# Layer 2 of a cross network for two chunks at once, its sums and activation for four chunks on 128 partitions

## The chip, the cores and the metric

The kernel runs on one core of one Trainium2 chip. The metric is the device time of one launch in microseconds; lower is better. All data are fp32.

## The reference

A recommendation model: 32 embedding rows per sample, a compressed interaction network (CIN) of three layers on them, then a tower of three dense layers.

```python
e = jnp.stack([tbl_0[ids[:, 0]], ..., tbl_31[ids[:, 31]]], axis=1)      # (512, 32, 32)
# _cin(e, (W0, W1, W2), (b0, b1, b2)):
h = x
for i, (W, b) in enumerate(zip(Ws, bs)):
    z = jnp.einsum('bhd,bmd,ohm->bod', h, x, W.reshape(O, H, F))
    z = jax.nn.relu(z + b[None, :, None])
    if i < n_layers - 1:
        h, direct = (z[:, :half, :], z[:, half:, :])
    else:
        direct = z
    directs.append(direct)
z = jnp.sum(jnp.concatenate(directs, axis=1), axis=-1)                  # (512, 129)
h = jnp.concatenate([z, dense_ctx], axis=1)                             # (512, 145)
h = jnp.maximum(h @ W_top1 + b_top1, 0.0)                               # 512
h = jnp.maximum(h @ W_top2 + b_top2, 0.0)                               # 256
y = h @ W_top3
```

Layers 0 and 1 have 128 outputs. Layer 2 has a single one: `W2` is (1, 64 x 32), so its einsum is q = W2^T h1 (32 values for each sample and position), then the product q x and the sum over 32 fields, then the bias and ReLU, then the sum over 32 positions. This is the part that changes.

## The kernel before

The 512 samples are cut into 16 chunks of 32 samples, so a chunk has 32 x 32 = 1024 columns (sample, position) for each field. Four chunks make a group. Every engine has its own program, and semaphores tie them together. Each program has the same frame: stages 0 and 1 written out, a loop of three turns over stages r = 2 to 5 of a group, and stages 14 and 15 written out. Stage n works on layer 1 of chunk n and on layer 0 of chunk n + 1.

In a stage:

- VectorE forms products of 128 x 2048: two `prod` for layer 0 of the next chunk (L558, `x` times `xs_lo`), and for layer 1 four times i = 0 to 3 the three operations `raw` (L611), `prod` (L558) and `part_lo` (L634). Behind the first `raw` come `parts` (L588, for layer 0's last term), the reduction of `direct` to `feat` (L641) and that of `z2` to `z2sum` (L658). Behind the third `prod` comes `qprod` (L652), which is q times `xq`.
- ScalarE rounds each `raw` to `part_hi` (L408), copies layer 0 out of PSUM as `hid` (L422) and layer 1 as `direct` (L451) and `h1` (L456), and copies the sum of layer 2 out as `z2` (L465), with bias and ReLU.
- TensorE multiplies the products with the weights, which are held in SBUF: L693 for `prod` (fp32, each matmul two records in the trace), L702 for the split parts, L729 for `parts`. Layer 2 is two small pieces between them: `layer2_q` (L741) after the products of i = 1, for the chunk before, and `layer2_sum` (L752) after those of i = 3.
- GpSimd gathers the embedding rows. SyncE stores them field by field to `x_fields` in memory and loads them back, shifted and repeated: `x4`, `xs_lo`, `xs_hi`, `xq16` and `xq`. SyncE's queue is in order; each `wait_apart` in it holds what stands behind.

`h1` of a chunk lies on partitions 64 to 127. `layer2_q` has four matmuls (64 rows, 32 columns, 256 positions), one for each quarter of the chunk, which write the four column tiles of the one PSUM bank `q_ps`. After `qprod` on 128 partitions (quarter, field) `layer2_sum` is one matmul with `ones`, which leaves 4 rows of 256. So `z2`, `z2sum` and the rows of `feat_small` use 4 partitions. The reduction `z2sum` for chunk c is made two stages later.

The tower works on columns `TB[0]` = 0 to 447 inside stage 15 and on the last 64 behind it. `tower1` (L758, L762) adds two matmuls for each of four tiles of 128 outputs: 128 rows of `feat`, and 20 rows of `feat_small` (4 of z2, 16 dense). `tower2` is L802, `tower3` L812. PSUM bank `more_ps` is used by the tower alone.

Of the kernel before, what the change touches and what calls it, by code (L numbers as in the profile page):

```python
# [58 lines left out]
def build(nc, table, ids, first_row, dense_t, w0a, w0b, w16, w1, w2, bias_cin, b2, wt1a, wt1b, bt1,  # L59
# [4 lines left out]
    with ExitStack() as ctx:  # L64
# [73 lines left out]
        ones = sb("ones", [P, 4])  # L138
        mask = sb("mask", [4, 4, NBQ])
# [3 lines left out]
        more_ps = ps("more_ps", [P, 512])  # L143
        q_ps = ps("q_ps", [P, 512])
# [47 lines left out]
        s_spread = sem("z2sum_spread")  # L192
        s_m1 = sem("tower1_ready")
# [66 lines left out]
        def stages(eng, stage):  # L260
# [39 lines left out]
        def _(sp):  # L300
# [38 lines left out]
            def spread(g, k):  # L339
# [52 lines left out]
        def _(act):  # L392
# [53 lines left out]
            def copy_z1(g, r):  # L446
# [6 lines left out]
                if after(g, r)[0]:  # L453

                    act.wait_ge(s_q, c)
                nc.scalar.activation(h1[H:P, :], z[H:P, :], ACT.Relu, bias=bias_sb[H:P, 1:2]).then_inc(s_z1e, 1)  # L456

            def copy_z2(g, r):

                c = KC * g + r  # L460
                act.wait_ge(s_s, c + 1)
                if not (isinstance(g, int) and g == 0 and r == 0):

                    act.wait_ge(s_z2s, c)
                nc.scalar.activation(z2[:], s_ps[0:4, 0:Q4], ACT.Relu,  # L465
                                     bias=b2_sb[:, 0:1]).then_inc(s_z2, 1)
# [14 lines left out]
            def stage(g, r):  # L481
# [13 lines left out]
                if before:  # L495
                    copy_z2(g, r - 1)
# [14 lines left out]
            copy_z2(NG - 1, KC - 1)  # L511
# [9 lines left out]
        def _(dve):  # L521
# [69 lines left out]
            def layer1(g, r, i):  # L591
# [25 lines left out]
                if i == 0 and next1:  # L617
                    parts_16(g, r + 1)
                    if before:
                        sum_direct(g, r - 1)  # L620
                        if not (isinstance(g, int) and g == 0 and r == 1):
                            sum_z2(g, r - 2)
                pair(pairs1(g, r, i), ring1(g, r, i), hid[:, s, 0, :], xs)
                if i == 1 and not next1:
                    sum_z2(g, r - 2)
                    spread_z2(0)
                    sum_direct(g, r - 1)
                if before and i == 2:
                    layer2(g, r - 1)
# [14 lines left out]
            def layer2(g, r):  # L644

                c = KC * g + r
                dve.wait_ge(s_q, c + 1)
                dve.wait_ge(s_xq[r % KC], 64 * (g + r // KC + 1))
                if not (isinstance(g, int) and g == 0 and r == 0):

                    dve.wait_ge(s_s, c)
                dve.tensor_tensor(qprod[:], q_ps[:, 0:Q4], xq[:, r % KC, :], ALU.mult).then_inc(s_qp, 1)  # L652

            def sum_z2(g, r):

                c = KC * g + r
                dve.wait_ge(s_z2, c + 1)
# [237 lines left out]
```

## Time and profile before

| | |
|---|---|
| three runs | 626.16, 623.62, 625.17 us |
| median | 625.17 us |
| span of the profiled execution | 621.6 us, 3.6 below the median of the runs |
| TensorE busy | 579.0 us (93%) |
| VectorE busy | 534.8 us (86%) |
| ScalarE busy | 295.0 us (47%) |
| GpSimd busy | 324.6 us (52%) |

The span goes from the first to the last instruction of the profiled execution; its own time is not told beside that, so the span stands for it and the runs lie 2.0 to 4.6 us above. In the trace PE is TensorE's matmuls, PEld its weight loads, DVE VectorE, ACT ScalarE, SP SyncE. Successive instructions of an engine overlap a little in their records, so from one start to the next counts, not the sum of the durations.

### The profile page before, as it was taken

The numbers are of one execution on the slowest core, as the hardware profiler recorded it, in microseconds if no ns is written. First come the engines' busy times: TensorE is split into PE (matmuls) and PEld (weight loads), VectorE is DVE, ScalarE is ACT, GpSimd is POOL, SyncE is SP. The second block draws the span as 40 slices with busy tenths as digits, with TensorE's granted clock in tenths as the row PEclk, the third lists the DMA queues.
The fourth block names the chain that finished last, engine by engine and source line by source line (L and its number), as shares of the span: only waits on it lengthen the run. The fifth ranks groups of instructions, "written<-read, shape, count | busy, mean of one in ns | idle before, by whom it ended". The sixth has DMA issues, their size and how long they took to land.

```text
span 621.6 us, 6234 instructions
## 1 busy us (share of the span) xinstructions
PE 579.0 (93%) x1888; PEld 318.9 (51%) x1888; DVE 534.8 (86%) x317; ACT 295.0 (47%) x255; POOL 324.6 (52%) x135
## 2 busy tenths in 40 slices
PE   0068999999999999999999999999999999999998
PEld 0023555556555555555555555555555555555456
DVE  1327999999999999999999999999999999999920
ACT  0034637372644637472735546373727456365222
POOL 5773888894999989888787969600000000000000
PEclk9997999999999999999999999999999999999997
DMA  6879795939496885949494967859393958606000
GB/s 183 187 170 210 161 209 114 208 100 199 99 206 128 177 171 134 209 95 202 102 204 94 206 139 163 183 122 200 91 207 86 202 104 187 135 0 136 0 0 1
DMA packets 39102, 88.93 MB, mean 143 GB/s; under 512 B 9226, under 2 KB 19850, under 8 KB 39086
## 3 DMA queue, kind: packets, MB, share of 16 engines
q1 hardware_dynamic: 32816, 83.98, 63.5%
q0 software_dynamic: 4096, 2.11, 1.9%
q10 hardware_dynamic: 2174, 2.65, 1.4%
q8 instruction: 8, 0.13, 0.1%
q14 instruction: 8, 0.07, 0.0%
HBM read 84.51 MB, written 4.20 MB: 143 GB/s over the span
## 4 chain that ended last, share of the span: by engine, by line
PE 86%; DMA 3%; POOL 2%; DVE 2%; SPq 2%; ACT 2%; issue 1%; DVEq 0%
PE z_ps L693 49%; PE z_ps L702 29%; POOL gathered L280 2%; PE z_ps L729 2%; PE q_ps L741 1%; DMA xq<-x_fields 1%; DMA gathered<-in_table,rows_sb 1%; PE z0b_ps L752 1%; PE z_ps L802 1%; SPq L336 1%; DVE raw L611 1%; DVE prod L558 1%; ACT hid L422 1%; ACT part_hi L408 1%; SPq L330 1%
## 5 line engine op out<-in xcount | busy, mean ns | idle before, releaser
L693 PE MATMUL z_ps<-prod,w_sb 128*128 128x512 f32 x752 | 338.4, 596 | 31.3 <-DVE prod L558 31.3
L280 POOL DMA_INDIRECT gathered<-in_table,rows_now x96 | 274.8, 2863 | 41.9 <-issue 27.4
L693 PEld LDWEIGHTS z_ps<-prod,w_sb 128*128 128x128 f32 x752 | 142.0, 191 | 188.0 <-issue 182.2
L408 ACT ACTIVATE part_hi<-raw 128x1536 fp32r<-128x1536 f32 (+1 forms) x64 | 115.6, 1807 | 82.7 <-DVE raw L611 82.3
L634 DVE TENSOR_TENSOR part_lo<-raw,part_hi 128x1536 fp32r<-128x1536 f32 (+1 forms) x64 | 137.5, 2148 | 8.5 <-ACT part_hi L408 8.5
L422 ACT ACTIVATE hid<-z_ps,bias_sb 32x1024 f32<-32x1024 f32 (+1 forms) x90 | 99.6, 1107 | 56.5 <-PE z_ps L729 55.4
L702 PE MATMUL z_ps<-part_hi,w_hi 128*128 128x512 f32 x240 | 93.8, 466 | 0.0
L558 DVE TENSOR_TENSOR prod<-x,xs_lo 128x2048 f32<-128x2048 f32 x32 | 72.0, 2286 | 21.9 <-DMA xs_lo<-x_fields 21.9
L702 PE MATMUL z_ps<-part_hi,w_lo 128*128 128x512 f32 x240 | 76.9, 396 | 0.0
L702 PE MATMUL z_ps<-part_lo,w_hi 128*128 128x512 f32 x240 | 76.8, 396 | 0.0
L611 DVE TENSOR_TENSOR raw<-hid,xs_lo 128x2048 f32<-128x2048 f32 x32 | 73.0, 2280 | 0.0
L558 DVE TENSOR_TENSOR prod<-hid,xs_hi 128x2048 f32<-128x2048 f32 x32 | 73.0, 2280 | 0.0
L611 DVE TENSOR_TENSOR raw<-hid,xs_hi 128x2048 f32<-128x2048 f32 x32 | 73.0, 2280 | 0.0
L558 DVE TENSOR_TENSOR prod<-hid,xs_lo 128x2048 f32<-128x2048 f32 x32 | 72.8, 2274 | 0.0
L702 PEld LDWEIGHTS z_ps<-part_hi,w_hi 128*128 128x128 f32 x240 | 42.9, 188 | 34.1 <-issue 28.7
L702 PEld LDWEIGHTS z_ps<-part_hi,w_lo 128*128 128x128 f32 x240 | 45.3, 189 | 10.9
L702 PEld LDWEIGHTS z_ps<-part_lo,w_hi 128*128 128x128 f32 x240 | 45.1, 188 | 11.1
L465 ACT ACTIVATE z<-z0b_ps,b_sb 4x256 f32<-4x256 f32 x16 | 7.5, 466 | 74.5 <-PE z0b_ps L752 74.5
L280 POOL DMA_INDIRECT gathered<-in_table,rows_sb x32 | 33.3, 1042 | 13.8 <-issue 9.1
L451 ACT ACTIVATE direct<-z_ps,bias_sb 64x1024 f32<-64x1024 f32 x16 | 17.8, 1110 | 43.5 <-PE z_ps L702 43.5
L292 POOL COPY rows_now<-rows_sb 128x32 int32 x3 | 16.3, 5417 | 18.9 <-DMA gathered<-in_table,rows_now 10.9
L641 DVE TENSOR_REDUCE feat<-direct 128x1024 f32 (+1 forms) x16 | 19.4, 1211 | 3.2 <-ACT direct L451 3.2
(62 smaller groups left out, 232.4 us busy)
## 6 DMA issues: line engine op xcount, KB each, us to landing
xs_hi<-x_fields SPq DMA_DIRECT2D x64, 512.0 KB, 8.8
xs_lo<-x_fields SPq DMA_DIRECT2D x56, 512.0 KB, 8.6
x<-x_fields SPq DMA_DIRECT2D x64, 128.0 KB, 2.7
x_fields<-gathered SPq DMA_DIRECT2D x32, 128.0 KB, 10.3
xs_lo<-x_fields SPq DMA_DIRECT2D x16, 256.0 KB, 6.8
xq<-x_fields SPq DMA_DIRECT2D x128, 32.0 KB, 9.0
gathered<-in_table,rows_now POOLq DMA_INDIRECT x96, 7.7
w_sb<-in_w ACTq DMA_DIRECT2D x1, 512.0 KB
```

Source lines behind the costliest of these rows:

```text
L280: pool.indirect_dma_start(out=gathered[:, k, i, :], out_offset=None, in_=table, in_offset=bass.IndirectOffsetOnAxis(ap=rows[:, i:i + 1], a ...
L292: pool.tensor_copy(rows_now[:], rows_sb[:, bass.ts(g, KC), :]).then_inc(s_rows_now, 1)
L408: nc.scalar.activation(flat(part_hi, i % SRING, i), flat(raw, i % RAWS, i), ACT.Copy).then_inc(s_part_hi, 1)
L422: return nc.scalar.activation(out, z[lo:lo + n, :], ACT.Relu, bias=bias_sb[lo:lo + n, 0:1])
L451: nc.scalar.activation(direct[0:H, r % 2, :], z[0:H, :], ACT.Relu, bias=bias_sb[0:H, 1:2]).then_inc(s_direct, 1)
L558: dve.tensor_tensor(prod[:, to, :, :], x0.unsqueeze(1).broadcast_to([P, 2, C]), x1, ALU.mult).then_inc(s_prod, 1)
L611: dve.tensor_tensor(raw[:, i % RAWS, :, :], hid[:, s, 1, :].unsqueeze(1).broadcast_to([P, 2, C]), xs, ALU.mult).then_inc(s_raw, 1)
L634: dve.tensor_tensor(flat(part_lo, i % SRING, i), flat(raw, i % RAWS, i), flat(part_hi, i % SRING, i), ALU.subtract).then_inc(s_part_lo, 1)
L641: dve.tensor_reduce(feat[:, bass.ts(c, NB)], direct[:, r % 2, :].rearrange("p (b d) -> p b d", d=D), AX.X, ALU.add).then_inc(s_dsum, 1)
L693: last = pe.matmul(out[:, half, :], weights[j], prod[:, at, j, HC * half:HC * half + HC], start=start and j == 0, stop=stop and j == 1)
L702: return pe.matmul(z1_banks(g, r)[:, half, :], w, p[:, at, j, HC * half:HC * half + HC], start=False, stop=ends)
L729: last = pe.matmul(z0_banks(g, r)[:, j // 2, Q4 * (j % 2):Q4 * (j % 2) + Q4], w[:, j, :], parts16[:], start=False, stop=w is w16_lo and j ...
```

## The change

Layer 2 handles a pair of chunks. The even chunk's `h1` stays on partitions 64 to 127, the odd one's goes to partitions 0 to 63, and `w2_sb` holds the weights on both halves. `layer2_q` now has eight matmuls, and `q_ps` two banks, one for each chunk of the pair; the second bank is also the tower's `more_ps`. `qprod` of a pair is one operation of 128 x 512. `layer2_sum` runs once in a group, with four matmuls onto the four column tiles (`ones` has 32 columns now), and for the last group in two halves. `z2`, `z2sum` and `feat_z2` use 128 partitions: one copy (L465 before) and one reduction (L658 before) for four chunks. `feat_z2` has 128 rows for the tower (`wt1z`, the z2 row of the weights repeated; a mask puts zeros where a row doesn't belong), and the 16 dense inputs are a matmul of their own with `wt1d`. SyncE loads `xq` of a slot when the pair that used it is done.

```diff
-        qprod = sb("qprod", [P, Q4])
-        z2 = sb("z2", [4, Q4])
-        z2sum = sb("z2sum", [4, NCH, NBQ])
+        qprod = sb("qprod", [P, KC, Q4])
+        z2 = sb("z2", [P, Q4])
+        z2sum = sb("z2sum", [P, NG, NBQ])
         feat = sb("feat", [P, B])
-        feat_small = sb("feat_small", [4 + NDENSE, B])
+        feat_z2 = sb("feat_z2", [P, B])
+        dense = sb("dense", [NDENSE, B])
...
-        more_ps = ps("more_ps", [P, 512])
-        q_ps = ps("q_ps", [P, 512])
+        q_ps = ps("q_ps", [P, 2, 512])
+        more_ps = q_ps[:, 1, :]
...
+        def pairs2(g, r):
+            return (KC // 2) * g + r // 2
...
-                    wait_apart(sp, s_qp, c - 3)
+                    wait_apart(sp, s_qp, pairs2(g, k - 2))
                 load_xq(c, k, 0, xq, s_xq)
...
-                nc.scalar.activation(h1[H:P, :], z[H:P, :], ACT.Relu, bias=bias_sb[H:P, 1:2]).then_inc(s_z1e, 1)
+                at = H if r % 2 == 0 else 0
+                nc.scalar.activation(h1[at:at + H, :], z[H:P, :], ACT.Relu, bias=bias_sb[H:P, 1:2]).then_inc(s_z1e, 1)
...
-                if before:
-                    copy_z2(g, r - 1)
+                if r == KC:
+                    copy_z2(g, 0, P)
...
+            dve.memset(feat_z2[:, KC * NB * (NG - 1):B], 0.0).then_inc(s_zero, 1)
...
-                        if not (isinstance(g, int) and g == 0 and r == 1):
-                            sum_z2(g, r - 2)
+                        if r == KC + 1:
+                            sum_z2(g, g, 0, P)
...
                 if i == 1 and not next1:
-                    sum_z2(g, r - 2)
-                    spread_z2(0)
+                    sum_z2(NG - 1, NG - 1, 0, H)
+                    spread_z2(0, P, 0, NG - 1, 0, KC)
+                    dve.wait_ge(s_spread, 1)
+                    spread_z2(0, H, NG - 1, NG, 0, 2)
                     sum_direct(g, r - 1)
-                if before and i == 2:
-                    layer2(g, r - 1)
+                if r % 2 == 0 and r > 0 and i == 2:
+                    layer2(g, r - 2)
...
-                dve.tensor_tensor(qprod[:], q_ps[:, 0:Q4], xq[:, r % KC, :], ALU.mult).then_inc(s_qp, 1)
+                dve.tensor_tensor(qprod[:, k:k + 2, :], q_ps[:, :, 0:Q4], xq[:, k:k + 2, :], ALU.mult).then_inc(s_qp, 1)
...
                 for j in range(4):
-                    last = pe.matmul(q_ps[F * j:F * j + F, 0:Q4], w2_sb[H:P, :], h1[H:P, Q4 * j:Q4 * j + Q4],
-                                     start=True, stop=True)
+                    for i, at in enumerate((H, 0)):
+                        last = pe.matmul(q_ps[F * j:F * j + F, i, 0:Q4], w2_sb[at:at + H, :],
+                                         h1[at:at + H, Q4 * j:Q4 * j + Q4], start=True, stop=True)
...
-                pe.matmul(s_ps[0:4, 0:Q4], ones[:], qprod[:], start=True, stop=True).then_inc(s_s, 1)
+                for k in ks:
+                    last = pe.matmul(s_ps[F * k:F * k + F, 0:Q4], ones[:], qprod[:, k, :], start=True, stop=True)
...
-                pe.wait_ge(s_spread, n + 1)
-                pe.matmul(bank1(n, i)[:, lo:hi], wt1b_sb[:, P * i:P * i + P], feat_small[:, lo:hi],
+                pe.matmul(bank1(n, i)[:, lo:hi], wt1d_sb[:, P * i:P * i + P], dense[:, lo:hi],
+                          start=False, stop=False)
+                pe.wait_ge(s_spread, n + 2)
+                pe.matmul(bank1(n, i)[:, lo:hi], wt1z_sb[:, P * i:P * i + P], feat_z2[:, lo:hi],
                           start=False, stop=True).then_inc(s_m1, 1)
...
-                    if i == 1 and before:
-                        layer2_q(g, r - 1)
-                    if i == 3 and before:
-                        layer2_sum(g, r - 1)
+                    if i == 1 and r % 2 == 0 and r > 0:
+                        layer2_q(g, r - 2)
+                    if i == 3 and r == KC:
+                        layer2_sum((KC // 2) * (g + 1), g, range(KC))
+                    if i == 3 and isinstance(g, int) and KC * g + r == NCH - 2:
+                        layer2_sum((KC // 2) * NG - 1, NG - 1, range(2))
```

How the instructions stand. TensorE, in the loop, stage r = 3, around the products of i = 3; before:

```order
L690 REGISTER_ALU
L693 MATMUL z_ps<-prod,w_sb 128x512 x4
L752 MATMUL z0b_ps<-qprod,ones 4x256
L705 REGISTER_ALU
L702 MATMUL z_ps<-part_hi,w_hi 128x512 x2
L702 MATMUL z_ps<-part_lo,w_hi 128x512 x2
```

The same place of the changed kernel, whose lines are some 16 higher:

```order
L706 REGISTER_ALU
L709 MATMUL z_ps<-prod,w_sb 128x512 x4
L721 REGISTER_ALU
L718 MATMUL z_ps<-part_hi,w_hi 128x512 x2
L718 MATMUL z_ps<-part_lo,w_hi 128x512 x2
```

The sum (L752, into `z0b_ps`, the bank of `s_ps`) has gone from this stage, as has q from its place behind i = 1. In stage r = 4 both stand, q with twice the matmuls (one row of eight) and the sum with four:

```order
L758 MATMUL q_ps<-h,w_sb 32x256 x8
L721 REGISTER_ALU
L718 MATMUL z_ps<-part_hi,w_hi 128x512 x2
L718 MATMUL z_ps<-part_lo,w_hi 128x512 x2
...
L769 MATMUL z0b_ps<-qprod,ones 32x256 x4
```

TensorE in stage 15, between the parts of i = 0 and those of i = 1; before:

```order
L702 MATMUL z_ps<-raw,w_odd 128x512
L758 MATMUL z_ps<-feat,wt1a_sb 128x448
L762 MATMUL z_ps<-feat_small,wt1b_sb 128x448
L758 MATMUL z_ps<-feat,wt1a_sb 128x448
L762 MATMUL z_ps<-feat_small,wt1b_sb 128x448
L693 MATMUL z_ps<-prod,w_sb 128x512 x4
L741 MATMUL q_ps<-h,w_sb 32x256 x4
```

and in the changed kernel:

```order
L718 MATMUL z_ps<-raw,w_odd 128x512
L776 MATMUL z_ps<-feat,wt1a_sb 128x448
L779 MATMUL z_ps<-dense,wt1d_sb 128x448
L783 MATMUL z_ps<-feat_z,wt1z_sb 128x448
L776 MATMUL z_ps<-feat,wt1a_sb 128x448
L779 MATMUL z_ps<-dense,wt1d_sb 128x448
L783 MATMUL z_ps<-feat_z,wt1z_sb 128x448
L709 MATMUL z_ps<-prod,w_sb 128x512 x4
L718 MATMUL z_ps<-part_hi,w_hi 128x512 x2
```

Each tower tile has a third matmul, and q is gone from stage 15 (the last pair's stands behind it). VectorE in a stage of the loop, from `parts` to the next `prod`; before:

```order
L588 SCALAR_TENSOR_TENSOR parts<-prod,signs,round 128x256
L641 ISA
L641 TENSOR_REDUCE feat<-direct 128x32
L658 ISA
L658 TENSOR_REDUCE z2sum<-z 4x8
L557 REGISTER_ALU
L558 TENSOR_TENSOR prod<-hid,xs_lo 128x2048
```

and in the changed kernel, in stages r = 2, 3 and 4:

```order
L601 SCALAR_TENSOR_TENSOR parts<-prod,signs,round 128x256
L656 ISA
L656 TENSOR_REDUCE feat<-direct 128x32
L570 REGISTER_ALU
L571 TENSOR_TENSOR prod<-hid,xs_lo 128x2048
```

The z2 reduction has gone from there and stands in r = 5 alone.

## Rows read from the trace of the kernel before

**Rows 1.** The page's head.

```profile
span 621.6 us, 6234 instructions
```

**Rows 2.** Busy time by stretch: stages 1 to 14, stage 15, the tail.

```profile
87.18:568.97 481.79, 481.79 (x1583) 265.89 (x1583) 462.42 (x267) 253.20 (x211) 264.18 (x86) 1.00 0.71 150
568.97:603.15 34.18, 34.18 (x106) 17.37 (x106) 23.65 (x15) 10.85 (x10) 0.00 (x0) 1.00 0.11 22
603.15:621.60 18.45, 15.78 (x74) 10.55 (x73) 2.26 (x4) 5.90 (x12) 0.00 (x0) 0.83 0.01 1
```

(A stretch and its length; busy us with counts of PE, PEld, DVE, ACT, POOL; granted clock, DMA share, GB/s.)

**Rows 3.** The chain of waits in one stage: start, us, what.

```profile
307.87 3.43 PE z_ps L693 x8
...
314.87 3.43 PE z_ps L693 x8
...
321.11 3.43 PE z_ps L693 x8
...
328.07 6.87 PE z_ps L693 x16
```

**Rows 4.** Timeline of VectorE: start, duration, instruction, idle time before and releaser.

```profile
302.14 2.27 DVE L611 TENSOR_TENSOR raw<-hid,xs_lo 128x2048 f32<-128x2048 f32 x1
...
313.97 2.29 DVE L634 TENSOR_TENSOR part_lo<-raw,part_hi 128x2048 fp32r<-128x2048 f32 x1 [0.41 <-ACT part_hi L408]
...
318.38 2.29 DVE L558 TENSOR_TENSOR prod<-hid,xs_hi 128x2048 f32<-128x2048 f32 x1
...
327.18 0.42 DVE L578 TENSOR_TENSOR prod<-xq 128x256 f32<-128x256 f32 x1
...
330.83 0.48 DVE L588 SCALAR_TENSOR_TENSOR parts<-prod,signs,round 128x256 fp32r<-128x256 f32 x1 [1.02 <-ACT round L399]
...
332.36 0.40 DVE L658 TENSOR_REDUCE z2sum<-z 4x256 f32 x1
332.69 2.27 DVE L558 TENSOR_TENSOR prod<-hid,xs_lo 128x2048 f32<-128x2048 f32 x1
...
347.56 0.41 DVE L652 TENSOR_TENSOR qprod<-q_ps,xq 128x256 f32<-128x256 f32 x1
...
352.78 2.28 DVE L558 TENSOR_TENSOR prod<-hid,xs_hi 128x2048 f32<-128x2048 f32 x1
```

**Rows 5.** Timeline of ScalarE in the same stage.

```profile
304.45 1.92 ACT L408 ACTIVATE part_hi<-raw 128x2048 fp32r<-128x2048 f32 x1 [0.62 <-DVE raw L611]
...
328.11 1.11 ACT L451 ACTIVATE direct<-z_ps,bias_sb 64x1024 f32<-64x1024 f32 x1 [2.53 <-PE z_ps L702]
```

**Rows 6.** Timeline of TensorE's weight loads, at the fourth layer-1 product.

```profile
320.72 0.42 PEld L693 LDWEIGHTS z_ps<-prod,w_sb 128*128 128x128 f32 x2
```

**Rows 7.** Timeline of TensorE at q and at the sum.

```profile
311.23 0.64 PE L741 MATMUL q_ps<-h,w_sb 64*32 64x256 f32 x8
...
324.48 0.59 PE L752 MATMUL z0b_ps<-qprod,ones 128*4 128x256 f32 x2
```

**Rows 8.** Groups by line and shape: count, busy us, mean ns, idle before.

```profile
L741 PE MATMUL q_ps<-h,w_sb 64*32 64x256 f32 x128 | 10.2, 388 | 0.2 <-ACT h L456 0.2
...
L652 DVE TENSOR_TENSOR qprod<-q_ps,xq 128x256 f32<-128x256 f32 x16 | 6.5, 408 | 1.0 <-PE q_ps L741 1.0
```

**Rows 9.** The chain of waits at the tower in stage 15.

```profile
577.06 0.95 PE z_ps L758 x2
```

**Rows 10.** Timeline of TensorE behind stage 15.

```profile
602.98 2.42 PE L802 MATMUL z_ps<-x,wt_sb 128*128 128x448 f32 x6
...
611.34 0.43 PE L758 MATMUL z0b_ps<-feat,wt1a_sb 128*128 128x64 f32 x2
...
612.06 0.43 PE L758 MATMUL z_ps<-feat,wt1a_sb 128*128 128x64 f32 x2
```

**Rows 11.** Timeline of VectorE at its first product.

```profile
27.96 2.29 DVE L558 TENSOR_TENSOR prod<-x,xs_lo 128x2048 f32<-128x2048 f32 x1 [9.34 <-DMA xs_lo<-x_fields]
```

**Rows 12.** Transfers into xq, from issue to landing.

```profile
DMA to landing us min/median/max: 8.4/9.0/10.9
```

More of the change, by code:

```diff
@@ L452, in copy_z1, with copy_z2 @@
                                      bias=bias_sb[0:H, 1:2]).then_inc(s_direct, 1)
[L453 to L466 removed]
+                if not (isinstance(g, int) and g == 0 and r < 2):
+                    act.wait_ge(s_q, pairs2(g, r))
+                at = H if r % 2 == 0 else 0
+                nc.scalar.activation(h1[at:at + H, :], z[H:P, :], ACT.Relu, bias=bias_sb[H:P, 1:2]).then_inc(s_z1e, 1)
+            def copy_z2(n, lo, hi):
+                act.wait_ge(s_s, n + 1)
+                if not isinstance(n, int) or n > 0:
+                    act.wait_ge(s_z2s, n)
+                nc.scalar.activation(z2[lo:hi, :], s_ps[lo:hi, 0:Q4], ACT.Relu,
+                                     bias=b2_sb[lo:hi, 0:1]).then_inc(s_z2, 1)
             def copy_tower(n, i, bank, dst, width, bias, ready, copied):
@@ L662, in spread_z2 @@
[L662 to L669 removed]
+                n = pairs2(g, r)
@@ new lines, in layer2, with sum_z2 @@
+                k = r % KC
+                dve.wait_ge(s_q, n + 1)
+                for i in range(k, k + 2):
+                    dve.wait_ge(s_xq[i], 64 * (g + r // KC + 1))
+                if k == 0 and not (isinstance(g, int) and g == 0):
+                    dve.wait_ge(s_s, g)
+                dve.tensor_tensor(qprod[:, k:k + 2, :], q_ps[:, :, 0:Q4], xq[:, k:k + 2, :], ALU.mult).then_inc(s_qp, 1)
+            def sum_z2(n, g, lo, hi):
+                dve.wait_ge(s_z2, n + 1)
+                dve.tensor_reduce(z2sum[lo:hi, bass.ds(g, 1), :].rearrange("p a b -> p (a b)"),
+                                  z2[lo:hi, :].rearrange("p (b d) -> p b d", d=D),
+                                  AX.X, ALU.add).then_inc(s_z2s, 1)
@@ new lines, in spread_z2 @@
+            def spread_z2(lo, hi, g0, g1, k0, k1):
+                dve.wait_ge(s_z2s, g1 + (1 if k0 else 0))
+                shape = [hi - lo, g1 - g0, 4 * (k1 - k0), NBQ]
+                at = slice(KC * NB * g0 + NB * k0, KC * NB * (g1 - 1) + NB * k1)
+                dve.tensor_tensor(feat_z2[lo:hi, at].rearrange("p (g j b) -> p g j b", g=g1 - g0, b=NBQ),
+                                  z2sum[lo:hi, g0:g1, :].unsqueeze(2).broadcast_to(shape),
+                                  mask[lo:hi, 4 * k0:4 * k1].unsqueeze(1).unsqueeze(3).broadcast_to(shape),
+                                  ALU.mult).then_inc(s_spread, 1)
@@ L817, in _ @@
             tower2(0, 0, range(0, 3))
-            layer2_q(NG - 1, KC - 1)
+            layer2_q(NG - 1, KC - 2)
             tower2(0, 0, range(3, 4))
             tower2(0, 1, range(0, 1))
-            layer2_sum(NG - 1, KC - 1)
+            layer2_sum((KC // 2) * NG, NG, range(2, KC))
             tower2(0, 1, range(1, 4))
```

77 lines of the change are left out of this document (32 added, 45 removed).

## The prediction

> **What bounds the kernel now.** I began with the span and the busy time of the engines by stretch. From 87.18 to 568.97 us TensorE is busy for 481.79 of 481.79 us, at a granted clock of 1.00; VectorE for 462.42, ScalarE for 253.20 [rows 1, 2]. These are the stages of chunks 1 to 14, so one stage takes 481.79 / 14 = 34.41 us. So TensorE is the bound, but VectorE is only 1.4 us a stage behind it, and the question is how soon it takes over.
>
> The chain of waits gives the price of layer 2 on TensorE. From one `prod` product to the next takes 321.11 - 314.87 = 6.24 us where nothing lies between, 314.87 - 307.87 = 7.00 us where `layer2_q` does, 328.07 - 321.11 = 6.96 us where `layer2_sum` does [rows 3]. So q costs 0.76 us and the sum 0.72 us. The bare stage is 34.41 - 0.76 - 0.72 = 32.93 us.
>
> Then VectorE's rows. It idles twice in a stage: 0.41 us before the third `part_lo` and 1.02 us before `parts` [rows 4].
> - The first wait closes a fixed chain: second `raw` on VectorE at 302.14, its rounding on ScalarE at 304.45 (ScalarE had idled 0.62 us for it), the hid and direct copies, the next rounding, then `part_lo` at 313.97. This is 11.83 us whatever VectorE does between [rows 4, 5].
> - The second closes a loop through TensorE. TensorE ends a stage at 328.07, ScalarE starts copying at 328.11, `parts` starts at 330.83 (2.76 us). From there to the end of the fourth layer-1 product is 352.78 + 2.28 - 330.83 = 24.23 us. TensorE's weight load for that product starts 0.05 us after its end (318.38 + 2.29 = 320.67, load at 320.72) and the stage ends 328.07 - 320.72 = 7.35 us later [rows 3, 4, 5, 6]. Sum: 2.76 + 24.23 + 0.05 + 7.35 = 34.39 us.
>
> So there are two rings of nearly the same length: TensorE's own work, 34.41 us, and this loop, 34.39 us. A cut helps only as far as both shrink.
>
> **The change, part by part.**
>
> *q for two chunks.* The eight matmul records of a q now take 0.64 us, where one lasts 0.388: two waves, each with four column tiles side by side, 0.64 - 0.39 = 0.25 us apart [rows 7, 8]. The new q has twice the tiles, on the other row half and the other bank. If row halves run side by side as column tiles do, it costs 0.76 us and eight more starts; eight starts and the streaming between lie in 0.25 us, so I count 0.03 us for them: 0.79 us. If they follow one another, two more waves make it 0.76 + 0.50 = 1.26 us. I take 0.79, since the nearest row is that of the column tiles. q is then run in stages 2, 4, ..., 14 and in the tail: 8 times instead of 15.
>
> The Trainium skill, page "TensorEngine Tiling (Array Packing)", sections "Tiling Modes" and "Restrictions and Gotchas", has eight independent tiles of 64x32, with the condition that different row tiles don't use the same PSUM bank at once. The change gives each half its bank, so by that page the low end holds; no row here shows two row halves at once.
>
> *The sum.* Four column tiles in place of one: 0.72 + 0.04 = 0.76 us, in stages 4, 8, 12, 14 and the tail. Cost of the wider tile from the same rows [rows 7].
>
> *VectorE.* The double qprod is at most 2 x 0.408 us [rows 8], 0.41 us more than now. It falls in the 11.83 us chain, whose end has 0.41 us to spare; so it costs nothing, and if that cover were short by 0.1 us it would be 0.1 us in seven stages. Stages without qprod gain nothing from it for the same reason. The z2 reduction is on the loop (332.36 to 332.69, 0.33 us [rows 4]); it stays only in stages 5, 9 and 13.
>
> *ScalarE.* z2 copies fall from 16 to 5, but ScalarE waits for TensorE behind them (2.53 us idle before the `direct` copy [rows 5]): nothing. The h1 copy to the other half keeps its shape and place, nothing.
>
> *New lengths.* The sum lies on the loop too (within the 7.35 us). Loop: 34.39 - 0.72 - 0.33 = 33.34 us with neither, 33.67 with the z2 reduction, 34.10 with the sum. TensorE: 32.93 bare, 33.72 with q, 34.48 with q and sum. VectorE alone, without its 1.02 us wait and the z2 reduction, would need 33.06. The longer one sets the stage:
> - 1, 3, 7, 11: 33.34 (loop)
> - 2, 6, 10: 33.72 (TensorE)
> - 4, 8, 12, 14: 34.48 (TensorE)
> - 5, 9, 13: 33.67 (loop)
>
> Sum 4 x 33.34 + 3 x 33.72 + 4 x 34.48 + 3 x 33.67 = 473.45 us, against 481.79: **-8.3 us**.
>
> *Stage 15* is all TensorE (34.18 of 34.18 us, VectorE 23.65 [rows 2]). It loses q and sum, -1.48. Each of four tower tiles gets a third matmul of 448 columns. One such matmul inside a run of the same kind takes 2 x 0.375 = 0.75 us (six records in 2.42 us, less the last record's end); one of the pair that alternates between 20 and 128 rows takes 0.95 [rows 9, 10]. The added one is a 16-row matmul between two of 128 rows, and the z2 one grows from 20 to 128 rows, so the number of alternations stays; I take 0.75, with 0.95 as the upper end. +3.0 us; net **+1.5 us**. The three small z2 operations that VectorE now does there instead of two are hidden by its 10 us of idle time.
>
> *Tail* (603.15 on): q and sum +0.07. Four more 64-column matmuls; a pair now takes 612.06 - 611.34 = 0.72 us [rows 10], so one is at most 0.36; without an alternation less, I take 0.25. **+1.1 us**, bounds 0 and 1.5. The granted clock here is 0.83 on average [rows 2], so when it falls can move the tail by about 1 us either way.
>
> *Start.* One more load and 0.25 MB. When VectorE has folded the weights it idles 9.34 us for `xs_lo` [rows 11]: nothing, until that cover is used up. The clearing of `feat_z2` lies in the same idle time.
>
> *SyncE.* For even chunks the `xq` load now waits for the qprod of the running stage (347.56 us [rows 4]) instead of an older one. Its end, four issues of 0.5 us each and at most 10.9 us to landing [rows 12] give about 361. It is needed one stage after 327.18 [rows 4], at 361.6, and the median of 9.0 leaves some 2.5 us. Behind it in the queue stands only `xs_hi`, which waits for a later product anyway. Nothing.
>
> Sum: -8.3 + 1.5 + 1.1 = **-5.7 us**. The profiled execution has a span of 621.6 us [rows 1] and would go to 615.9; the median of the runs is 3.6 us above that span, so 625.17 - 5.7 = **619.4 us**. What a measurement can tell from no change is about 0.5%, or 3.1 us.
>
> **Rivals.**
> - *Row halves follow one another.* For it: no row shows them side by side. Against: the column tiles do it. Price 0.47 us in seven stages bound by TensorE and in the tail, +3.8: 623.2 us.
> - *The loop is shorter than I read it.* The 0.05 us after the product may be chance, since the weight load also stands at its usual distance from the one before. Then TensorE alone counts: 14 x 32.93 + 7 x 0.79 + 4 x 0.76 = 469.6, -12.2, total 615.5 us.
> - *Another VectorE or ScalarE wait holds the stage at 34.4.* VectorE works 462.42 of 481.79 us, so it would need 1 us of a wait not seen now. Nothing is gained in the stages and the tower's 2.6 us remain: 627.8 us, within 0.5%.
> - *Slower: xq comes late.* In stages 3, 5, ..., 13 layer 0 of the next chunk ends with a product that reads `xq`; each us beyond the 2.5 us of cover is paid in all six. It turns the forecast into a loss of over 3.1 us from (5.7 + 3.1) / 6 + 2.5 = 4.0 us of extra lateness, 633 us at 4.8. Against: all landings lie between 8.4 and 10.9 us [rows 12].
>
> **How the numbers follow.** Forecast 0.62, its own range 617 to 621.5; row halves in turn 0.14; shorter loop 0.12; another wait 0.08; late xq 0.04. The range 615.5 to 623.5 takes in the row-half case and the short loop and leaves out the last two. Faster by over 0.5% (below 622.0): the forecast, the short loop and a little of the row-half case, 0.78. Within 0.5%: the rest of it and the other wait, 0.16. Slower: 0.06.
>
> **What would show it.** TensorE should show gaps before the fourth layer-1 product in odd stages, released by VectorE, of 0.4 to 0.7 us, and none in even ones; the q group of 16 records should last about 0.67 us (1.14 if the halves follow one another); the 1.02 us wait before `parts` should shrink in even stages but remain; stage pairs should run near 33.3 to 33.7 and 33.7 to 34.5 us. Stage 15 should be near 35.7 us. The prediction is wrong if TensorE still shows no gaps at all, if a wait for `xq` appears, or if odd stages stay at 34.4.

## The result and the profile after

| | before | after |
|---|---|---|
| median of 5 runs each, in turn | 625.17 us | 619.58 us |
| lowest to highest | 623.18 to 626.65 us | 617.45 to 620.13 us |
| ratio | | 0.9905, 95% interval 0.9882 to 0.9927 |
| span of the profiled execution | 621.6 us | 618.0 us (own time 619.77) |

The change takes 5.6 us away. The same three stretches as in [rows 2], then stages 2 to 5 one by one. The columns are those of [rows 2].

```profile
87.83:560.46 472.63, 471.09 (x1583) 264.92 (x1582) 458.90 (x250) 248.95 (x201) 164.83 (x86) 1.00 0.73 153
560.46:596.14 35.68, 35.68 (x105) 18.79 (x104) 23.00 (x14) 10.27 (x9) 0.00 (x0) 1.00 0.10 20
596.14:618.00 21.86, 19.17 (x93) 13.86 (x91) 2.55 (x4) 6.01 (x12) 0.00 (x0) 0.74 0.01 1
121.08:154.78 33.70, 33.70 (x120) 18.99 (x119) 33.39 (x20) 17.60 (x14) 26.23 (x14) 1.00 0.77 165
154.78:188.02 33.24, 33.16 (x104) 18.81 (x103) 31.87 (x17) 17.51 (x14) 15.61 (x8) 1.00 0.78 161
188.02:222.49 34.47, 34.47 (x128) 19.07 (x127) 34.16 (x21) 18.08 (x15) 15.91 (x8) 1.00 0.78 164
222.49:256.06 33.57, 33.17 (x104) 18.82 (x103) 31.43 (x17) 17.51 (x14) 16.57 (x9) 1.00 0.73 152
```

The stretches of [rows 2] are cut 0.17 us later than these, which begin where TensorE's first record of a stretch begins. Cut in the same way, the kernel before has for stages 1 to 14 and for the tail:

```profile
87.02:568.80 481.78, 481.78 (x1583) 265.89 (x1582) 462.41 (x267) 253.20 (x211) 264.33 (x86) 1.00 0.71 150
602.98:621.59 18.61, 15.95 (x75) 10.72 (x73) 2.26 (x4) 5.90 (x12) 0.00 (x0) 0.83 0.01 1
```

By stretch: the start is 87.83 - 87.02 = 0.81 us longer, stages 1 to 14 are 481.78 - 472.63 = 9.15 us shorter, stage 15 is 1.50 us longer (35.68 against 34.18), and the tail is 3.25 us longer (21.86 against 18.61), at a granted clock of 0.74 where it was 0.83. Together -3.6 us, the difference of the two spans.

The medians differ by 5.6 us. Most of the 2.0 us between the two differences comes from which executions were profiled. In the 40 later runs of the kernel before, a run's time lies 1.9 to 2.2 us above its own span. So its profiled execution, with a span of 621.6 us, took about 623.7 us, some 1.5 below the median; the one of the kernel after took 619.77, 0.2 above its median.

In the stages the reader sees three cases. Stage 2 (q) and stage 4 (q and sum) are all TensorE: 33.70 of 33.70 and 34.47 of 34.47 us. In stages 3 and 5 TensorE is idle for 0.1 to 0.4 us. The timeline of TensorE and of its weight loads shows the new q, the new sum, and the gap of stage 5:

```profile
138.81 0.66 PE L758 MATMUL q_ps<-h,w_sb 64*32 64x256 f32 x16
...
249.72 0.30 PEld L709 LDWEIGHTS z_ps<-prod,w_sb 128*128 128x128 f32 x2 [0.84 <-DVE prod L571]
...
557.01 0.63 PE L769 MATMUL z0b_ps<-qprod,ones 128*32 128x256 f32 x4
```

Sixteen records of q take 0.66 us, where eight took 0.64 [rows 7]: the row halves run side by side. The gap is at the fourth layer-1 product and is released by VectorE's `prod`. The timeline of VectorE in stage 5 has what stands ahead of it:

```profile
225.42 0.48 DVE L601 SCALAR_TENSOR_TENSOR parts<-prod,signs,round 128x256 fp32r<-128x256 f32 x1 [1.40 <-ACT round L406]
...
226.95 0.41 DVE L674 TENSOR_REDUCE z2sum<-z 128x256 f32 x1
227.28 2.28 DVE L571 TENSOR_TENSOR prod<-hid,xs_lo 128x2048 f32<-128x2048 f32 x1
...
242.98 2.29 DVE L649 TENSOR_TENSOR part_lo<-raw,part_hi 128x2048 fp32r<-128x2048 f32 x1 [0.74 <-ACT part_hi L415]
...
247.39 2.28 DVE L571 TENSOR_TENSOR prod<-hid,xs_hi 128x2048 f32<-128x2048 f32 x1
```

And the chain of waits of the same stage ends with that product and the work of TensorE behind it:

```profile
247.47 2.21 DVE prod L571
249.68 0.04 issue
249.73 3.70 PE z_ps L709 x8
253.43 2.80 PE z_ps L718 x12
256.23 0.86 PE z_ps L709 x2
```

TensorE's two pieces are 3.70 + 2.80 = 6.50 us, and the next stage begins at 256.23. Stage 3 has the same 6.50.

### The profile page after: what moved, and what is told of

Same layout as the page of the kernel before. It is cut to its first block, busy times and chain, and to the rows that moved or that the text cites. A ratio compares the mean times of both kernels' runs of the same rounds, so it can differ in the third digit from the quotient of the medians.

```text
span 618.0 us, 6218 instructions
## 1 busy us (share of the span) xinstructions
PE 572.2 (93%) x1904; PEld 322.1 (52%) x1904; DVE 531.0 (86%) x300; ACT 290.3 (47%) x244; POOL 225.7 (37%) x135
## 4 chain that ended last, share of the span: by engine, by line
PE 66%; DVE 11%; issue 8%; ACT 7%; DMA 3%; POOL 2%; SPq 2%; DVEq 0%; ACTq 0%
PE z_ps L709 37%; PE z_ps L718 21%; DVE raw L624 5%; DVE prod L571 5%; ACT part_hi L415 3%; ACT hid L429 3%; POOL gathered L287 2%; PE z_ps L745 2%; DMA gathered<-in_table,rows_sb 1%; DMA xq<-x_fields 1%; PE z_ps L825 1%; SPq L343 1%; PE q_ps L758 1%; PE z0b_ps L835 1%; SPq L337 1%
## 5 line engine op out<-in xcount | busy, mean ns | idle before, releaser
L287 POOL DMA_INDIRECT gathered<-in_table,rows_now x96 | 185.0, 1927 | 123.4 <-DMA x_fields<-gathered 94.0
L718 PE MATMUL z_ps<-part_hi,w_hi 128*128 128x512 f32 x240 | 99.0, 488 | 0.0
L718 PEld LDWEIGHTS z_ps<-part_hi,w_hi 128*128 128x128 f32 x240 | 44.4, 189 | 35.0 <-issue 29.6
L406 ACT ACTIVATE round<-prod 128x256 fp32r<-128x256 f32 x16 | 6.7, 417 | 31.6 <-DVE prod L591 31.3
L464 ACT ACTIVATE h<-z_ps,bias_sb 64x1024 f32<-64x1024 f32 x16 | 17.8, 1110 | 0.4
```

The costliest lines, as they stand in the source:

```text
L287: pool.indirect_dma_start(out=gathered[:, k, i, :], out_offset=None, in_=table, in_offset=bass.IndirectOffsetOnAxis(ap=rows[:, i:i + 1], a ...
L464: nc.scalar.activation(h1[at:at + H, :], z[H:P, :], ACT.Relu, bias=bias_sb[H:P, 1:2]).then_inc(s_z1e, 1)
L718: return pe.matmul(z1_banks(g, r)[:, half, :], w, p[:, at, j, HC * half:HC * half + HC], start=False, stop=ends)
```

## The experiments

Seven of the ten kernels are edits of the kernel after, one (experiment 7) an edit of the kernel before, and the last two join edits. The ratios are all to the kernel before, timed in the same series; kernels are compared with each other through them, with an uncertainty of 1.2 to 2 us, and by the stage lengths of their traces. From one kernel with the same code in a stage to the next these repeat to about 0.02 us, except in stage 1, which came out between 33.23 and 33.41 us.

### 1. q on one row half

Do the row halves run side by side? Here ScalarE writes both chunks' h1 to partitions 64 to 127, and all eight tiles use one row half; banks, counts and order stay. (To make room, a buffer used only at the start is laid over `qprod`.)

```diff
-        h1 = sb("h1", [P, C])
+        h1 = sb("h1", [P, 2, C])
...
-                nc.scalar.activation(h1[at:at + H, :], z[H:P, :], ACT.Relu, bias=bias_sb[H:P, 1:2]).then_inc(s_z1e, 1)
+                nc.scalar.activation(h1[H:P, r % 2, :], z[H:P, :], ACT.Relu, bias=bias_sb[H:P, 1:2]).then_inc(s_z1e, 1)
...
-                    for i, at in enumerate((H, 0)):
+                    for i, at in enumerate((H, H)):
```

> Both chunks of a pair leave their h1 on partitions 64 to 127 (two buffers), so the eight q matmuls use one row half; the banks stay two. Theory A (row halves run side by side in the changed kernel, and TensorE sets the even stages): a q group lasts about 1.1 to 1.2 us instead of 0.67, each even stage and the tail grow by 0.47 us, 8 x 0.47 = 3.8 us: about 623.4 us; odd stages stay at 33.25. Rival (the gain comes from fewer q groups alone, not from the halves): no longer than 0.1 us a group, 619.6 us.

Median 621.52 us; ratio 0.9948 (0.9929 to 0.9967), so 2.7 us above the kernel after. TensorE's timeline, then stages 2 and 3:

```profile
138.31 1.09 PE L757 MATMUL q_ps<-h,w_sb 64*32 64x256 f32 x16
```

```profile
120.59:154.72 34.13, 34.13 (x121) 19.27 (x120) 33.56 (x21) 17.61 (x14) 26.02 (x14) 1.00 0.80 166
154.72:187.97 33.25, 33.16 (x105) 18.81 (x104) 31.81 (x17) 17.52 (x14) 15.87 (x8) 1.00 0.75 160
```

The time was expected at about 623.4 us. The same sixteen records take 1.09 us in place of 0.66. All of it is paid in the even stages (34.13 against 33.70), nothing in the odd ones (33.25 against 33.24), and stages 1 to 14 sum to 475.61 us, 2.98 more. This is the first rival's world, made on purpose; the kernel after isn't in it. Of the gain in the stages a third hangs on the two row halves.

### 2. One more VectorE operation in the loop

If odd stages are set by the loop through VectorE, a 0.33 us operation there lengthens the odd ones and no even one. The kernel adds to stages 1 to 14 a reduction of the same shape, of data that nobody needs, where the z2 reduction stands.

```diff
+                        dve.tensor_reduce(spare_sum[:, bass.ds(KC * g + r, 1), :].rearrange("p a b -> p (a b)"),
+                                          w1_sb[:, 0:2, :].rearrange("p t (b d) -> p (t b) d", d=D),
+                                          AX.X, ALU.add)
```

> The changed kernel with one more reduction of 128 x 256 on VectorE (0.33 us from start to start) between parts and the next prod in every stage from 1 to 14; its result is used by nothing. Theory A (a loop through VectorE, ScalarE and the end of TensorE's stage sets stages 1, 3, 5, ..., TensorE sets 2, 4, 6, ...): odd stages grow by 0.33 us (33.25 to 33.58, 33.57 to 33.90), even ones stay at 33.70 and 34.46: +2.3 us, about 621.9 us. Rival B (TensorE alone is the bound): no change, 619.6 us. Rival C (VectorE is the bound everywhere): 14 x 0.33 = +4.6 us, 624.2 us.

Median 620.88 us; ratio 0.9951 (0.9934 to 0.9967), 2.9 us above after. Stages 1, 2 and 4:

```profile
87.28:120.87 33.59, 33.17 (x105) 18.82 (x104) 32.67 (x19) 17.53 (x14) 29.01 (x16) 1.00 0.78 164
120.87:154.56 33.69, 33.69 (x121) 18.99 (x120) 33.38 (x20) 17.61 (x14) 26.45 (x14) 1.00 0.78 162
...
188.14:222.60 34.46, 34.46 (x129) 19.07 (x128) 34.14 (x22) 18.06 (x15) 16.17 (x8) 1.00 0.78 163
```

Odd stages go from 33.25 to 33.59 us (those with a z2 reduction from 33.57 to 33.90), even ones stay at 33.69 and 34.46. The stages sum to 474.91 us, 2.28 more, which is seven times 0.33. TensorE has as much to do in both kernels, so TensorE sets the even stages and something through VectorE the odd ones. The rivals by which TensorE alone or VectorE everywhere counts fall here. That it is the loop and not VectorE's own work alone is shown by experiment 5.

### 3. q for each chunk again

This kernel keeps the two row halves and banks but runs one chunk's q in every stage.

```diff
-                    if i == 1 and r % 2 == 0 and r > 0:
-                        layer2_q(g, r - 2)
+                    if i == 1 and before:
+                        layer2_q(g, r - 1)
```

> The changed kernel with q undone: q once per chunk as before, four matmuls in each stage from 1 to 15, everything else as changed. Theory A (two rings): the 0.76 us of q fills the odd stages only up to TensorE's 33.69 us, where the loop had them at 33.25 or 33.57, so +0.44 in stages 1, 3, 7, 11, +0.12 in 5, 9, 13 and the full 0.76 in stage 15: +2.9 us, about 622.5 us. Rival B (TensorE alone): 8 x 0.76 less 0.03 each in the even stages, about +5.8 us, 625.4 us.

Median 620.84 us; ratio 0.9949 (0.9929 to 0.9969), 2.75 us above after. Stages 1, 4 and 15:

```profile
87.56:121.23 33.67, 33.67 (x112) 18.96 (x111) 32.74 (x19) 17.52 (x14) 29.10 (x16) 1.00 0.80 167
...
188.57:223.00 34.43, 34.43 (x120) 19.04 (x119) 33.68 (x20) 18.00 (x15) 15.86 (x8) 1.00 0.76 161
562.04:598.45 36.41, 36.41 (x112) 18.85 (x111) 23.00 (x14) 10.28 (x9) 0.00 (x0) 1.00 0.10 19
```

An odd stage rises only from 33.25 to 33.67 us, not by the whole 0.73 of a q, since TensorE had an idle gap there; stage 15, where it had none, rises by 0.73. Pairing the q is worth 1.85 us in stages 1 to 14 and 0.73 in stage 15. The rest of the gain in the stages, 481.79 - 474.48 = 7.3 us, comes from the sum and z2 for four chunks at once, nearly all of it from the sum, which TensorE no longer has in ten of the fourteen stages (34.41 against 33.67 us).

### 4. The dense rows in the same operand; and the dense operand padded to 128 rows

The tower has three matmuls a tile since z2's part fills 128 partitions and the dense features stand apart on 16. Two kernels ask what the third costs. In the first the dense rows and their weights stand on free partitions of z2's operand, and the third matmul is gone.

```diff
+            act.dma_start(feat_z2[4:4 + NDENSE, :], dense_t).then_inc(s_dense, 16)
...
-                pe.matmul(bank1(n, i)[:, lo:hi], wt1d_sb[:, P * i:P * i + P], dense[:, lo:hi],
-                          start=False, stop=False)
-
-                pe.wait_ge(s_spread, n + 2)
+                pe.wait_ge(s_spread, 2 * n + 4)
```

> The changed kernel with the tower's third matmul taken out: the 16 dense inputs are put on 16 unused rows of the z2 features (and the matching weight rows), and VectorE writes the z2 rows in six small operations instead of three large ones. Theory A (the third matmul costs 0.75 us for each of four tiles in stage 15 and 0.23 us each in the tail, all on TensorE's path): stage 15 goes from 35.7 to 32.7 us, the tail loses 0.9 us or more (up to 3 if the granted clock then falls later, as in the kernel before): 613.6 to 615.7 us. Rival (the z2 rows written in more operations become a wait, or the added matmuls were hidden): 617 us or more.

Median 609.21 us; ratio 0.9758 (0.9741 to 0.9776), 9.2 us below after. Stage 15 and the tail:

```profile
560.00:591.09 31.09, 31.09 (x96) 17.94 (x95) 23.38 (x16) 10.39 (x9) 0.00 (x0) 1.00 0.11 22
591.09:607.24 16.15, 13.46 (x85) 8.84 (x83) 2.70 (x5) 5.90 (x12) 0.00 (x0) 0.92 0.01 1
```

That is 4.4 to 6.5 us faster than the 613.6 to 615.7 expected: stage 15 and the tail both gave more. Stage 15 loses 4.6 us, where four matmuls of 0.75 us would be 3.0. TensorE's timeline of one tower tile shows why. First the kernel after:

```profile
566.86 0.92 PE L776 MATMUL z_ps<-feat,wt1a_sb 128*128 128x448 f32 x2
567.70 1.01 PE L779 MATMUL z_ps<-dense,wt1d_sb 16*128 16x448 f32 x2
568.64 1.02 PE L783 MATMUL z_ps<-feat_z,wt1z_sb 128*128 128x448 f32 x2
569.50 0.92 PE L776 MATMUL z_ps<-feat,wt1a_sb 128*128 128x448 f32 x2
```

The starts are 0.84, 0.94 and 0.86 us apart, 2.64 us a tile. Three such matmuls among their like would take 3 x 0.75 = 2.25 us, so the two passages of a tile, from 128 rows to 16 and back, cost 0.39 us, about 0.2 each. To see that it is the passage and not the number of matmuls, the second kernel keeps the third one and gives it 112 rows of zeros:

```diff
-        dense = sb("dense", [NDENSE, B])
+        dense = sb("dense", [P, B])
```

> The changed kernel with the dense inputs and their weights filled up with zero rows to 128 rows, so the third tower matmul stays but no longer alternates between 16 and 128 rows. In the run with the dense rows inside the z2 matmul stage 15 took 31.09 us, 4.58 less than the changed kernel's 35.67, where the third matmul was priced at 3.0. Theory A (the other 1.6 us are the alternation between 16-row and 128-row matmuls, 0.4 us a tile): stage 15 at 34.1 us, all of its 448-column matmuls 0.75 us apart. Rival (the third matmul itself costs 1.1 us): stage 15 stays at 35.67. The tail should lose some 0.5 to 0.6 us beside what the granted clock does there; the time about 617.5 us.

Median 615.00 us; ratio 0.9844 (0.9829 to 0.986). TensorE's timeline, then stage 15:

```profile
566.70 0.92 PE L776 MATMUL z_ps<-feat,wt1a_sb 128*128 128x448 f32 x2
567.45 0.92 PE L779 MATMUL z_ps<-dense,wt1d_sb 128*128 128x448 f32 x2
568.20 0.92 PE L783 MATMUL z_ps<-feat_z,wt1z_sb 128*128 128x448 f32 x2
```

```profile
560.30:594.41 34.11, 34.11 (x104) 19.47 (x103) 22.91 (x14) 10.39 (x9) 0.00 (x0) 1.00 0.11 21
```

The starts are 0.75 us apart. With eight times the rows in that matmul the kernel is faster: stage 15 falls by 35.68 - 34.11 = 1.57 us, four tiles of 0.39 each. The time is 2.5 us below the 617.5 expected: the tail took 16.92 us at a granted clock of 0.93, where the profile of after has 21.86 at 0.74. Two passages a tile cost 0.4 us, the matmul itself 0.75 ((34.11 - 31.09) / 4). The Trainium skill, page "TensorEngine Tiling (Array Packing)", section "Tiling Modes", says that changing the tiling mode, and not just the tile, drains TensorE. It gives no duration and doesn't say whether a matmul of 16 rows next to one of 128 is such a change. If it is, the rows agree; the 0.2 us a passage is theirs.

The tail holds the same tower for the last 64 columns. From its first matmul to the last layer's it takes 4.35 us in the profile of after, 3.73 in experiment 5's, whose code is the same there but whose clock fell later, 2.63 with the padded operand and 1.73 without the third matmul. So 2.0 of the rest of experiment 4's gain is this. 4.6 + 2.0 = 6.6 of 9.2 us; the rest, 2.6 us with an uncertainty of some 1.7, goes with the tail's clock (0.92 here, 0.74 in the profile of after). The runs agree with it: the mean granted clock was 0.983 to 0.986 in the five runs of the kernel after and 0.988 to 0.990 in the five without the third matmul. I saw that it goes together, and made no experiment that sets the clock.

### 5. The reductions ahead of `parts`

If the loop is what holds the odd stages, VectorE can shorten it by doing the two reductions while it waits for the rounding, not behind `parts`.

```diff
                 if i == 0 and next1:
-                    parts_16(g, r + 1)
                     if before:
-                        sum_direct(g, r - 1)
                         if r == KC + 1:
                             sum_z2(g, g, 0, P)
+                        sum_direct(g, r - 1)
+                    parts_16(g, r + 1)
```

> The changed kernel with VectorE's reductions of direct and of z2 placed before parts instead of behind it, where VectorE waits for ScalarE's rounding. Theory A (the loop TensorE's end, copies, parts, reductions, fourth prod sets the odd stages): the loop gets shorter by 1.1 us, and VectorE's own work (about 32.97 us, 33.30 with the z2 reduction) takes over: odd stages 33.25 to 33.0 and 33.57 to 33.3, even ones unchanged: -1.9 us, about 617.7 us. Rival B (the stage was bound by VectorE's own work already, or by TensorE): no change, 619.6 us.

Median 615.24 us; ratio 0.9845 (0.9823 to 0.9867), 3.75 us below after. Stages 3 and 5, then VectorE's timeline at the head of stage 5:

```profile
154.96:187.90 32.94, 32.94 (x105) 18.82 (x104) 31.80 (x17) 17.51 (x14) 26.63 (x15) 1.00 0.78 164
222.37:255.33 32.96, 32.96 (x105) 18.82 (x103) 31.55 (x17) 17.51 (x14) 27.78 (x14) 1.00 0.73 158
```

```profile
221.54 2.28 DVE L624 TENSOR_TENSOR raw<-hid,xs_lo 128x2048 f32<-128x2048 f32 x1
223.74 0.41 DVE L674 TENSOR_REDUCE z2sum<-z 128x256 f32 x1
224.07 1.21 DVE L656 TENSOR_REDUCE feat<-direct 128x1024 f32 x1
225.28 0.49 DVE L601 SCALAR_TENSOR_TENSOR parts<-prod,signs,round 128x256 fp32r<-128x256 f32 x1
```

`parts` follows without a wait, where it waited 1.40 us in the kernel after, and stage 3 is all TensorE at 32.94 us: the bare stage that the prediction worked out as 32.93. VectorE does the same operations in both kernels, only in another order, so its own work was not what held the odd stages. Stage 5, with the z2 reduction, is as short, which was not expected (33.3). My reading, not tested by itself, is that with the loop gone VectorE is ahead by the slack of the even stages and takes the reduction from it. Stage 1 alone stays long (33.29 us; 33.37 in experiment 6), and is 32.97 in the kernel that joins experiments 4 and 5; why stays open. Stages 1 to 14 sum to 469.96 us, 2.67 less than in the kernel after, where 1.9 was expected. The remaining 1.1 us is within the uncertainty.

### 6. The rounding ahead of the copies, and the edits together

The other way to shorten the loop: ScalarE does the rounding that `parts` waits for before the two copies of the layer-1 banks.

```diff
-                    round_16(g, r + 1)
+                    if not before:
+                        round_16(g, r + 1)
...
+                if next1 and not (isinstance(g, int) and KC * g + r == NCH - 2):
+                    round_16(g, r + 2)
```

> The changed kernel with ScalarE's rounding for layer 0's last term placed before its copies of layer 1 (direct and h1) instead of behind them, VectorE's order as it is. Theory A (the loop goes through ScalarE: direct, h1, rounding, 2.76 us): parts no longer waits for TensorE's end, only the reduction of direct does; VectorE's own work takes over in the odd stages as in the run with the sums first: -1.9 us, about 617.7 us, and the wait before parts vanishes. Rival (the rounding now holds up the direct and h1 copies, since it waits for VectorE's product): even stages grow, 620 us or more.

Median 615.82 us; ratio 0.9865 (0.9844 to 0.9887), 2.5 us below after; stages 1 to 14 sum to 470.11 us. ScalarE's timeline ahead of stage 5:

```profile
220.66 0.42 ACT L406 ACTIVATE round<-prod 128x256 fp32r<-128x256 f32 x1 [1.59 <-DVE prod L594]
221.57 1.11 ACT L458 ACTIVATE direct<-z_ps,bias_sb 64x1024 f32<-64x1024 f32 x1 [0.49 <-PE z_ps L721]
```

The rounding is done before TensorE has ended the bank, so it costs ScalarE nothing, and even stages don't grow (33.72 and 34.46 us). Either edit cuts the loop at another place and both end at the same length, TensorE's own. Then experiments 4 and 5 together, and with 6 as well:

> Dense rows in the z2 matmul and the sums before parts, together. If both gains are of different stretches they add: 619.6 less 4.0 to 6.0 less 1.9, 611.7 to 613.7 us, faster than the kernel before by 1.8 to 2.2%. If they overlap (the sums first delay something that the tower needs), less.

> Dense rows in the z2 matmul, the sums before parts and ScalarE's rounding before its copies, all three. With the sums first TensorE sets every stage already (32.94 to 32.97 us without q), so the earlier rounding finds nothing left: stages as in the run with the two, 607.3 us. Rival (VectorE's remaining waits still cost something): 606 us or less.

Medians 607.33 us (0.9723, 0.9706 to 0.9741) and 606.88 us (0.971, 0.9696 to 0.9724). The two are not told apart: their stages 1 to 14 sum to 469.68 and 469.70 us. The first one's stages 1 to 14:

```profile
87.61:557.29 469.68, 469.68 (x1583) 264.98 (x1582) 459.29 (x250) 248.96 (x201) 236.65 (x86) 1.00 0.73 154
```

TensorE is busy for every microsecond of it, and of its stage 15, which takes 31.09 us again. The pair is (0.9905 - 0.9723) x 625 = 11.4 us faster than the kernel after; the two gains by themselves, 9.2 and 3.75, add up to 12.9, which is the same within the uncertainty. It is 4.4 to 6.4 us faster than expected, since the expectation had the price of the third matmul that experiment 4 found too low.

### 7. One more load at the start

The kernel before, with one more load of 0.25 MB among the weights, since stage 1 begins 0.81 us later in the profile of after.

```diff
+        again_sb = sb("again_sb", [P, U1])
...
-                 (wt1a_sb[:], wt1a), (wt1b_sb[:], wt1b), (bt1_sb[:], bt1), (wt2_sb[:], wt2),
+                 (wt1a_sb[:], wt1a), (wt1b_sb[:], wt1b), (again_sb[:], wt1a), (bt1_sb[:], bt1), (wt2_sb[:], wt2),
```

> The kernel before with one more 256 KB weight load in the queue of ScalarE at the start, used by nothing. Theory A (the 0.8 us by which the changed kernel starts stage 1 later in its profile comes from the larger loads, which delay the first gathers and stores): TensorE's first product at about 31.2 instead of 30.4 us, about 626 us. Rival (the start differs from run to run by as much): no change beyond that, 625.2 us.

Median 625.05 us; ratio 1.0005 (0.9992 to 1.0018): no change. In its trace TensorE's first product starts at 31.20 us, as theory A said, where it was 30.39, and stage 1 begins at 87.50, 0.48 later. But one trace of each can't show that the load does this. The kernels with the loads of the kernel after have their first product anywhere from 30.76 (experiment 6) to 32.76 us (experiment 5) and begin stage 1 anywhere from 86.86 to 87.95, and the one with still larger loads (the padded operand) has its first product at 30.43. So whether a load delays the first product stays open, and the 0.81 us between the two profiles can't be put down to the change. In the time nothing of it is seen.

## Why the prediction was right

Predicted 619.4 us in a range of 615.5 to 623.5; measured 619.58.

- **Two rings, stage by stage.** Right, the point on which the rest stood. Predicted 33.34 us for stages 3, 7 and 11, measured 33.24 or 33.25; 33.72 for 2, 6 and 10, measured 33.70; 34.48 for those with the sum, measured 34.43 to 34.47; 33.67 for 5, 9 and 13, measured 33.57. So the loop was 0.1 us shorter than I read it from the rows. The last term is where: TensorE's work from the fourth product to the end of the stage is 6.50 us, where the rows gave 7.35 less 0.72 for the sum, 6.63. The stages gave 9.15 us where 8.34 were counted: that term was sized 0.8 too small, mostly in the seven odd stages. Experiments 2, 5 and 6 show that the loop is real: lengthened, it costs only in odd stages; cut at either of two places, the odd stages after the first fall to TensorE's bare 32.95.
- **Row halves side by side.** Right: 0.66 us for the group (0.67 predicted), and experiment 1 shows what it would have been otherwise, 1.09 us (1.14 predicted for halves in turn) and about 3 us in the whole.
- **TensorE's gaps.** In odd stages before the fourth layer-1 product, released by `prod`, and none in even ones: right. Against the bare stage of 32.95 us they are 0.30 us without the z2 reduction and 0.62 with it, where I had said 0.4 to 0.7, so the first lies below the range; by the busy times, whose ends are modelled, 0.08 and 0.40.
- **The wait before `parts`.** Right for the even stages: it shrinks to 0.16 to 0.18 us from the 1.02 of [rows 4]. In the odd stages behind the first, of which nothing was said, it is 0.62 or 0.63 us (3, 7, 11) and 1.38 to 1.40 (5, 9, 13, each behind a stage with q and sum), the latter more than before. Over 14 stages it is 7.5 us (below), where the kernel before has 13.7.
- **VectorE's double qprod.** Hidden, as said, and cheaper than its bound, 682 ns and not 2 x 408. The wait of 0.41 us before `part_lo` [rows 4] is gone where qprod stands and is 0.74 us where it doesn't.
- **Stage 15.** Predicted +1.5, measured +1.50. The 0.75 us for the added matmul (experiment 4) and the unchanged number of passages between 20 or 16 rows and 128 were both right.
- **Tail.** Predicted +1.1. The code costs 3.73 - 2.79 = 0.94 us at the tower (experiment 5's profile against that of before, both at a granted clock of 1.00 there), against 1.0 for four matmuls at 0.25, and the profiles of before and after show +3.25. The rest goes with the clock (below). The prediction had allowed 1 us for it; in this one execution it was over 2.
- **xq.** The transfers land after 1.7, 9.8 and 12.0 us (least, median, most), some later than before, and TensorE or VectorE never wait for one after the start.
- **The chances.** The 0.16 for no change and 0.06 for slower don't follow from the list above them, which gives about 0.18 and 0.04; the forecast doesn't depend on it.

The waits of the kernel after over stages 1 to 14 hold the two lines of VectorE and those of TensorE's gaps (total us, times, longest):

```profile
DVE parts L601 <- ACT round L406: 7.5, 14, 1.4
DVE part_lo L649 <- ACT part_hi L415: 5.2, 7, 0.8
PEld z_ps L709 <- DVE prod L571: 4.6, 7, 0.8
```

The seven weight loads that wait for `prod` are those of the odd stages.

That the total came out within 0.2 us has a large share of chance. The stages gave 0.8 us more than counted, and the start and the tail in the profile took more; and the interval of the ratio is 2.8 us wide.

## What to carry to other kernels

Where the bound engine is busy all the time, look for a loop through the others that is nearly as long, before pricing a cut: here 1.5 us of TensorE's work went from odd stages and only 1.2 or 0.8 came back, until the reductions were put ahead of `parts`. Moving the work that needs nothing new ahead of the instruction that waits gave 3.75 us by the medians, 2.67 of it in the stages by the traces, for two reductions put first. Check also what shape stands beside what: an operand of 16 rows between two of 128 rows cost more than the same operand padded with zeros, and on a neighbour's free partitions its rows cost nothing.

## What the runs showed of the hardware

- **Passages between row sizes.** A 448-column float32 matmul takes 0.75 us among its like. A tile of 128, 16 and 128 rows takes 0.84 + 0.94 + 0.86 us, 0.39 more than three of them, and the pair of 128 and 20 rows in the kernel before 0.95 + 0.94, also 0.39 more.
- **Row halves.** Two row halves of 64 with their own banks run wholly side by side: 0.66 us for sixteen 64x32 records against 0.64 for eight, and 1.09 us when the sixteen share a row half. Two row halves on one bank were not tried.
- **The clock in the tail.** The granted clock is 1.00 (2.4 GHz) in stages 1 to 15 and falls to 0.50 (1.2 GHz) in the tail. (It is at 0.50 once more at the start, ahead of stage 1: 0.53 on average from 45 to 56 us in the profile of before.) That earlier fall comes while TensorE waits for `prod` (7.85 us idle, until 49.67); the one in the tail of the kernel after doesn't, for TensorE is busy by its records for 10.42 of the 10.59 us of the tail before it. It doesn't fall at the same place each time. The kernel after and experiment 5 have the same code there. In the first the clock fell 10.7 us into the tail, still inside the tower: the two records of a 64-column matmul grew from 0.43 to 0.69 us, and twelve one-column records took 2.67 us. In the second it fell after 13.9 us, and the tower and those twelve still ran at 1.00. TensorE's timelines, first after, then experiment 5:

```profile
606.73 0.53 PE L776 MATMUL z_ps<-feat,wt1a_sb 128*128 128x64 f32 x2
607.19 0.69 PE L779 MATMUL z_ps<-dense,wt1d_sb 16*128 16x64 f32 x2
...
608.29 2.67 PE L835 MATMUL z0b_ps<-wt_sb,hid 128*128 128x1 f32 x12
610.81 3.65 PE L825 MATMUL z_ps<-x,wt_sb 128*128 128x64 f32 x16
```

```profile
605.12 1.45 PE L835 MATMUL z0b_ps<-wt_sb,hid 128*128 128x1 f32 x12
606.44 2.71 PE L825 MATMUL z_ps<-x,wt_sb 128*128 128x64 f32 x16
```

  Five profiles have this tail (experiment 1's with a q that is 0.4 us longer). The later the clock fell, the shorter it was: 21.9 us (fall after 10.7, kernel after), 22.1 (11.4, experiment 1), 21.0 (11.7, experiment 2), 19.5 (13.4, experiment 6) and 19.1 (13.9, experiment 5). The 40 runs of the kernel before in the experiments' series show it without a profile: eleven runs with a mean granted clock of 0.984 or 0.985 took 625.4 us on average, eight with 0.990 to 0.992 took 623.8. What decides where the clock falls was not tried and stays open; a difference of 1 or 2 us between two single executions of such a kernel says little.
